# Graph attention scores: one fp32 matmul replaced by three fp32r passes over high and low parts

### Which function is being tuned?

```python
h = relu(layernorm(x))
q, k, v = heads(h @ Wq + bq), heads(h @ Wk + bk), heads(h @ Wv + bv)
scores = einsum('bhqd,bhkd->bhqk', q, k) / sqrt(64)
probs = softmax(scores + where(adj, 0.0, -9e15))
x = x + einsum('bhqk,bhkd->bhqd', probs, v) @ Wf + bf
h = relu(layernorm(x))
x = x + gat(h, adj)      # 12 heads: tanh, leaky relu, softmax over neighbours, elu, sigmoid gate
```

### What was edited?

Q and K are kept as a high and a low fp32r tile. ScalarE writes the high tile where it wrote fp32; VectorE gets six new operations in an iteration, one for each Q and K slot, that subtract the high tile from the projection in PSUM (bias added) to give the low tile. The projection's bank is free only after that. The factor 1/8 of the queries moves into the high and low weights of Wq, at set-up. A unit's two fp32 matmuls become six fp32r matmuls, and the two mask matmuls come after all six. A last line makes a DMA scratch area smaller.

```diff
-    qT, kT, v_sb = sb("qT", [P, KC, W]), sb("kT", [P, KC, W]), sb("v_sb", [P, T, H])
+    qT_hi, qT_lo = sb("qT_hi", [P, KC, W], F32R), sb("qT_lo", [P, KC, W], F32R)
+    kT_hi, kT_lo = sb("kT_hi", [P, KC, W], F32R), sb("kT_lo", [P, KC, W], F32R)
+    v_sb = sb("v_sb", [P, T, H])
...
-            "A": (lo_done, k + 1), "Q": (q_done, k + 1), "K": (k_done, k + 1), "V": (v_done, k + 1),
+            "A": (lo_done, k + 1), "Q": (qlo_done, k + 1), "K": (klo_done, k + 1), "V": (v_done, k + 1),
...
-                pe.wait_ge(q_done.sem, q_done.upto(p0, KC))
-                pe.wait_ge(k_done.sem, k_done.upto(p0, KC))
+                pe.wait_ge(qlo_done.sem, qlo_done.upto(p0, KC))
+                pe.wait_ge(klo_done.sem, klo_done.upto(p0, KC))
                 pe.wait_ge(mask_done.sem, mask_done.upto(p0, 1))
+            keys = slice(g * NODES, (g + 1) * NODES)
             for q in range(2):
                 t = 2 * g + q
                 o_q = o[:, q * NODES:(q + 1) * NODES]
-                nc.tensor.matmul(o_q, qT[rows, c, seg(t)], kT[rows, c, g * NODES:(g + 1) * NODES], start=True, stop=False)
-                last = nc.tensor.matmul(o_q, ident_b[:, :], mask[:, t, :], start=False, stop=True)
+                nc.tensor.matmul(o_q, qT_hi[rows, c, seg(t)], kT_hi[rows, c, keys], start=q == 0, stop=False, skip_group_check=True)
+                nc.tensor.matmul(o_q, qT_hi[rows, c, seg(t)], kT_lo[rows, c, keys], start=False, stop=False, skip_group_check=True)
+                nc.tensor.matmul(o_q, qT_lo[rows, c, seg(t)], kT_hi[rows, c, keys], start=False, stop=False, skip_group_check=True)
+            for q in range(2):
+                last = nc.tensor.matmul(o[:, q * NODES:(q + 1) * NODES], ident_b[:, :], mask[:, 2 * g + q, :],
+                                        start=False, stop=q == 1, skip_group_check=True)
             last.then_inc(use0.sem, 1)
...
+        def project_low(what, k):
+
+            o = bank_of(what, k)
+            if what == "Q":
+                dve.wait_ge(q_done.sem, q_done.upto(p0, k + 1))
+                nc.vector.scalar_tensor_tensor(qT_lo[:, k, :], o[:, :], bq8_c[:, k:k + 1], qT_hi[:, k, :].bitcast(F32),
+                                               ALU.add, ALU.subtract).then_inc(qlo_done.sem, 1)
+            else:
+                dve.wait_ge(k_done.sem, k_done.upto(p0, k + 1))
+                nc.vector.scalar_tensor_tensor(kT_lo[:, k, :], o[:, :], bk_c[:, k:k + 1], kT_hi[:, k, :].bitcast(F32),
+                                               ALU.add, ALU.subtract).then_inc(klo_done.sem, 1)
...
+            if p0 is not None and 0 <= slot - 1 < 2 * KC:
+                project_low(*PROJECTIONS[slot - 1])
             if p2 is not None and EARLY + 2 + slot < UNITS:
                 neighbours(EARLY + 2 + slot, p2)
...
-                    nc.scalar.activation(qT[:, k, :], o[:, :], ACT.Identity, bias=bq8_c[:, k:k + 1],
-                                         scale=float(HD) ** -0.5).then_inc(q_done.sem, 1)
+                    nc.scalar.activation(qT_hi[:, k, :], o[:, :], ACT.Identity, bias=bq8_c[:, k:k + 1]).then_inc(q_done.sem, 1)
                 elif what == "K":
-                    nc.scalar.activation(kT[:, k, :], o[:, :], ACT.Identity, bias=bk_c[:, k:k + 1]).then_inc(k_done.sem, 1)
+                    nc.scalar.activation(kT_hi[:, k, :], o[:, :], ACT.Identity, bias=bk_c[:, k:k + 1]).then_inc(k_done.sem, 1)
```

More of the change, by code:

```diff
@@ L236, in graph_layers @@
     q_done, k_done, v_done = sig("q_done", KC), sig("k_done", KC), sig("v_done", T)
+    qlo_done, klo_done = sig("qlo_done", KC), sig("klo_done", KC)
     max_done, exp_done, rinv_done = sig("max_done", UNITS), sig("exp_done", 2 * UNITS), sig("rinv_done", UNITS)
@@ L542, in tensor_body, with w_scale @@
                 output(t, range(KC)).then_inc(use0.sem, 1)
+    def w_scale(n):
+        return float(HD) ** -0.5 if w_names[n] == "Wq" else 1.0
     def weights_low(first, end):
@@ L548, in weights_low @@
             nc.vector.wait_ge(w_hi_done.sem, n + 1)
-            nc.vector.tensor_tensor(w_lo[w_names[n]][:, :, :], stage[n], w_hi[w_names[n]][:, :, :].bitcast(F32),
-                                    ALU.subtract).then_inc(w_lo_done.sem, 1)
+            nc.vector.scalar_tensor_tensor(w_lo[w_names[n]][:, :, :], stage[n], w_scale(n), w_hi[w_names[n]][:, :, :].bitcast(F32),
+                                           ALU.mult, ALU.subtract).then_inc(w_lo_done.sem, 1)
     def vector_body(dve, pn, p0, p1, p2):
@@ L784, in weights_high @@
             nc.scalar.wait_ge(w_in[n].sem, 16)
-            nc.scalar.activation(w_hi[w_names[n]][:, :, :], stage[n], ACT.Copy).then_inc(w_hi_done.sem, 1)
+            nc.scalar.activation(w_hi[w_names[n]][:, :, :], stage[n], ACT.Copy, scale=w_scale(n)).then_inc(w_hi_done.sem, 1)
     def scalar_body(act, pn, p0, p1, p2):
@@ L1142 @@
     }
-    nc = bacc.Bacc("TRN2", target_bir_lowering=False, num_devices=1)
+    nc = bacc.Bacc("TRN2", target_bir_lowering=False, num_devices=1, dynamic_dma_scratch_size=2048)
     arrays, args = {}, []
```

### Where does the old version spend its time?

How to read it: one execution, slowest core, us unless ns; L and a number is a source line. 1 busy time by engine, 2 the same in 40 slices (tenths; PEclk the granted TensorE clock), 3 DMA queues, 4 the chain that set the end, 5 groups by cost and what they waited for, 6 DMA issues and landing times.

```text
span 1851.8 us, 35395 instructions
## 1 busy us (share of the span) xinstructions
PE 1643.0 (89%) x12064; PEld 1213.1 (66%) x12064; DVE 1251.6 (68%) x3112; ACT 932.2 (50%) x2183; POOL 731.1 (39%) x813
## 2 busy tenths in 40 slices
PE   5998999899898998999999899998999899899734
PEld 4575857668586675857667585775857667585634
DVE  3446857668586766857677685766858668675857
ACT  3655454545546455453555546355553645546231
POOL 4123525335243353524335243443615335243344
PEclk9997979979799998979989898997979979898967
DMA  4000100001000010100001000010100001000000
GB/s 137 1 23 1 41 0 22 21 1 40 0 20 20 0 40 0 40 0 19 20 0 40 0 28 11 0 40 0 40 0 20 20 0 40 0 9 12 1 17 18
DMA packets 37645, 34.28 MB, mean 19 GB/s; under 512 B 18400, under 2 KB 37600, under 8 KB 37600
## 3 DMA queue, kind: packets, MB, share of 16 engines
q1 hardware_dynamic: 37600, 33.71, 6.0%
HBM read 21.12 MB, written 12.58 MB: 18 GB/s over the span
## 4 chain that ended last, share of the span: by engine, by line
issue 40%; PE 30%; POOL 16%; DVE 11%; ACT 1%; DMA 1%; POOLq 0%; SPq 0%; DVEq 0%; ACTq 0%
PE bank L405 7%; PE bank L336 5%; PE bank L338 4%; PE bank L337 4%; POOL part L936 3%; POOL hy L991 2%; PE bank L432 2%; POOL X L1000 2%; PE bank L406 2%; POOL G L1008 2%; POOL xb L971 2%; DVE h L625 2%; PE bank L387 2%; PE bank L417 2%; DVE Mp L577 2%
## 5 line engine op out<-in xcount | busy, mean ns | idle before, releaser
L577 DVE SCALAR_TENSOR_TENSOR Mp<-bank,d_neg,adj_n 128x256 bf16<-128x256 f32 x768 | 315.5, 474 | 30.9 <-PE bank L356 30.7
L405 PE MATMUL bank<-kT,qT 64*128 64x256 f32 x768 | 306.3, 483 | 19.1 <-DVE hT_lo L687 19.1
L701 DVE TENSOR_REDUCE nmax<-bank 128x2 f32<-128x512 f32 x192 | 132.2, 688 | 218.9 <-PE bank L406 218.7
L865 ACT ACTIVATE probs<-bank,nmax 128x256 f32<-128x256 f32 x384 | 178.1, 470 | 194.1 <-DVE nmax L701 194.0
L432 PE MATMUL bank<-probsT,v_sb 128*64 128x256 f32 x768 | 205.5, 464 | 51.9 <-DVE hT_lo L635 51.9
L1000 POOL TENSOR_TENSOR X<-G,X 128x792 bf16<-128x792 f32 x64 | 109.3, 1708 | 337.2 <-ACT X L896 337.2
L387 PEld LDWEIGHTS bank<-X,Mp 128*128 128x128 bf16 x4608 | 173.1, 103 | 42.4 <-issue 32.3
L405 PEld LDWEIGHTS bank<-kT,qT 64*128 64x128 f32 x768 | 128.4, 209 | 110.1 <-issue 62.4
L387 PE MATMUL bank<-X,Mp 128*128 128x66 bf16 x4608 | 190.2, 202 | 7.0 <-DVE Mp L577 7.0
L417 PE MATMUL bank<-ident,probs 128*128 128x128 f32 x768 | 147.0, 325 | 51.7 <-ACT probs L865 50.9
L432 PEld LDWEIGHTS bank<-probsT,v_sb 128*64 128x64 f32 x768 | 88.4, 159 | 124.3 <-issue 105.9
(11 more groups left out here) (142 smaller groups left out, 3929.9 us busy)
## 6 DMA issues: line engine op xcount, KB each, us to landing
x_sb<-in_x SPq DMA_DIRECT2D x16, 768.0 KB, 4.7
out<-hy SPq DMA_DIRECT2D x32, 384.0 KB, 2.4
adj_u<-in_adj SPq DMA_DIRECT2D x16, 128.0 KB, 4.5
adjT_u<-in_adjT SPq DMA_DIRECT2D x16, 128.0 KB, 2.5
y<-in_Wq SPq DMA_DIRECT2D x1, 576.0 KB, 6.0
hr<-in_Wk SPq DMA_DIRECT2D x1, 576.0 KB, 9.9
hy<-in_Wv SPq DMA_DIRECT2D x1, 576.0 KB, 9.9
gl<-in_Wf SPq DMA_DIRECT2D x1, 576.0 KB, 10.8
```

The costliest lines, as they stand in the source:

```text
L405: nc.tensor.matmul(o_q, qT[rows, c, seg(t)], kT[rows, c, g * NODES:(g + 1) * NODES], start=True, stop=False)
L577: last = nc.vector.scalar_tensor_tensor(Mp[:, n % 2, k, j, :], o[:, k * NODES:(k + 1) * NODES], d_neg[:, t, head + k:head + k + 1], adj_n[ ...
L701: nc.vector.tensor_reduce(nmax[:, s % 4, :], o[:, :].rearrange("p (q k) -> p q k", q=2), AX.X, ALU.max, negate=True).then_inc(max_done.sem, 1)
L865: nc.scalar.activation(probs[:, s % 4, q, :], o[:, q * NODES:(q + 1) * NODES], ACT.Exp, bias=nmax[:, s % 4, q:q + 1], accum_out=rsum[:, s ...
```

### How fast was the old version?

| what | value |
| --- | --- |
| time, median of 3 runs | 1832.18 us (1828.8 to 1842.79) |
| the profiled execution, its span | 1851.8 us |
| PE busy / PEld busy | 1643.0 us (89%) / 1213.1 us (66%) |
| DVE busy / ACT busy / POOL busy | 1251.6 us (68%) / 932.2 us (50%) / 731.1 us (39%) |
| score matmuls (L405), 768 records for 384 products | 306.3 us busy |
| mask matmuls (L406), 384 | 116.8 us busy |
| the maximum of one unit (L701, DVE, 128x512 from PSUM), mean | 688 ns |

### Faster or slower?

The kernel now needs 2.0% more time.

The changed kernel takes 1869.15 us (median of 4 executions, 1864.45 to 1872.58), beside 1830.49 us for the kernel before: a ratio of 1.0201, 95% interval 1.0160 to 1.0243. It is 2% slower.

A forecast was written before the change was run, and what follows sets the result against it. TensorE, busy 89% of the span, was taken to set the pace. Savings of 2.2 and 2 us less 1 us for VectorE gave about 3 us in each of 16 iterations, near 48 us: 1785 us, between 1740 and 1830.

The forecast's parts named there:

- the sum itself: Over the whole loop: savings less VectorE's charge make about 3 us in each of 16 iterations, near 48 us.
- The strongest way to the other side: Saved time only lengthens both waits, clock stays low, VectorE delays second layer's inputs 2 us an iteration: about 1860 us.
- A unit's scores: TensorE's scores for one unit: six fp32r passes and two masks take 1.05 us instead of 1.59, saving 0.54 us.
- the first units: Before the wait for the probabilities: four units' savings count, 2.2 us an iteration, as the first four steps start the chain.
- The next four: The four units after the first four, before the wait for the probabilities: their savings only lengthen that wait.
- Behind it: After the wait for the probabilities, at lowered clock: of about 3.3 us saved 2 count, since VectorE ends the second wait.
- The VectorE operations: Six new operations of 0.69 us, 4.1 us an iteration, mostly fit VectorE's idle time; 1 us is charged.

### Why was the prediction wrong, and what in it held?

The prediction was 1785 us, about 2.5% faster than before, between 1740 and 1830. The kernel took 1869 us, a ratio of 1.020 (1.016 to 1.024).

**The cause of the slowdown is that TensorE fetches its loop again on every jump back.** TensorE's program grew by 144 instructions ahead of the loop and 48 in it. Counted with the 56 instructions that seem to stand ahead of the program on the chip, the loop came to lie in 8 blocks of 256 instructions instead of 7. Then 133 packets of 256 instructions came over the instruction queue instead of 24, and at each of the 12 jumps TensorE stood still twice, for 2.1 and 2.8 us on average, each time until 2.4 to 3.0 us after such a packet had started. It did the transposes behind that at a lowered clock (0.50 of full speed; 2.82 us of them, where 0.60 and 1.09 us had done). With the loop unchanged but moved by 80 instructions at the program's front, the changed kernel took 1784.4 us and fetched 25 packets. The kernel before, moved by 128 instructions so that its loop lies in 8 blocks, took 1923.3 us (1.050 times its time) and fetched 132. So the fetches cost 85 us in the changed kernel, 7.1 us a jump: 85 us of loss over a gain of some 50.

The Trainium skill, page "Runtime: NRT & Kernel Launch", section "Instruction fetch mechanics", says that TensorE's instruction memory holds 128 KiB, that is 2048 instructions, refilled in blocks of 256, and that a taken branch to a place outside the window in hand forces a fetch. The packets of 16.4 KB and the stops behind the jump agree with that. A loop in 7 blocks isn't fetched again at all (24 or 25 packets for the whole run), so the window of two pages that the section also speaks of isn't what TensorE showed here.

**The step that failed** was the sum itself: "Net about 3 us in each of 16 iterations" counted engines, waits and clock, and had no term for the instructions, which cost 7.1 us at each of 12 jumps. The strongest way to the other side (longer waits, a lower clock, VectorE late by 2 us) named the wrong mechanism too; that its 1860 us lie near the 1869 is luck. The page before had the hint: an instruction queue with 24 packets for the whole run, about the program once through (6236 instructions, 24.4 blocks). A change that puts more instructions into a loop can alter that.

**The rest of the sum held in its total, in part by luck.** Without the fetches the change took 1784.4 us, 50 us less than the kernel before beside it, where 48 were forecast; but terms were off both ways. By the starts of the same matmuls in TensorE's timeline over the loop's 12 whole iterations (medians, us; "moved" is the changed kernel moved by 80 instructions):

```
stretch, by first matmul                    before   changed   changed, moved
Q products -> scores of unit 0               27.4      28.8       28.8
-> end of the wait for probabilities         35.8      35.2       33.8
-> end of the wait for the context    25.5 or 28.5      21.3       21.3
-> output products                            9.1      10.0       10.1
-> Q products of the next iteration          11.7      17.6       11.7
```

- A unit's scores were to fall from 1.59 to 1.05 us, a saving of 0.54. Up to the same kind of work they fell from 1.59 to 1.14 us, or from 1.51 to 1.06: 0.45 us.
- Of the first units, 2.2 us were to count; 2.0 did (35.8 to 33.8). The next four were only to lengthen the wait for the probabilities. TensorE's idle time ahead of those transposes rose from 51.7 to 85.7 us, 2.1 us an iteration.
- Behind it, 2 us were to count. It was more: 21.3 us where it had been about 25.5 in six of the 12 iterations and 28.5 in the others, less 1.0 in the next stretch, so about 3.2 or 6.2. The granted clock of this stretch goes with it: 0.75 and 0.67 before, 0.82 with the change. Why it rose isn't shown. The profiled execution of the kernel before (1851.8 us) was longer than the median, so the times bear out less than these rows.
- The VectorE operations were charged 1 us. They lengthen the Q-to-scores stretch by 1.4 us; without them, and so without the low terms of the scores, the moved change took 1756.1 us, 28 us less, or 1.8 us an iteration. So a larger gain behind the wait and a larger charge for VectorE partly cancel.
- Not seen: where the saved time of a unit comes from. With each mask behind its own passes the moved change took 1827.6 us, 0.3% under the kernel before, and a unit 1.35 us instead of 1.51. Three fp32r passes alone save 0.16 us of the 0.45; putting both masks behind all six passes saves the other 0.29, and made nearly all of the net gain (43 of 50 us).

The fetches cost 7.1 us a jump, and the turn of the loop shows 5.9 of it (17.6 less 11.7). The rest, about 1.4 us (35.2 less 33.8), is a lowered clock in the first step behind the projections. From the first unit's scores to the second's, in the changed kernel and in the moved one (length, busy time of PE, PEld, DVE, ACT, POOL, granted clock, DMA):

```profile
1566.26:1572.17 5.91, 5.91 (x26) 5.51 (x27) 3.78 (x8) 1.78 (x6) 4.11 (x7) 0.71 0.27 86
1382.21:1386.61 4.40, 4.40 (x26) 4.01 (x26) 3.63 (x7) 0.62 (x3) 3.46 (x6) 1.00 0.04 14
```

Both had waited 1.7 us for the low part just before. In the 11 iterations with this wait behind a jump, the first step ran at a lowered clock in all 11 in the changed kernel and in one in the moved one. Why the clock falls there, some 35 us behind a late turn, stays open.

### What carries over to other kernels?

Count instructions when a change puts more of them into a long loop, and read the instruction queue's packets in both profiles: if they jump from "the program once" to several for each iteration, and the engine waits for "issue" at the loop's start, the loop no longer stays at hand. Move the loop by some do-nothing instructions ahead of it before judging the change: here the same loop took 1784 or 1869 us by its place alone. And group matmuls of one type and shape: here a bf16 mask behind each three fp32r passes, instead of both masks behind all six, cost 0.29 us a unit, more than the 0.16 us that the passes alone saved.

### What did the runs show of the hardware that was not expected?

- A loop of 1584 or 1632 instructions on TensorE ran without another fetch when it lay in 7 blocks of 256, and was fetched whole (9 packets of 16.4 KB) on each jump when it lay in 8 (blocks counted with the inferred 56 instructions ahead of the program); the cost was 7.1 us a jump in the changed kernel, and 7.4 in the kernel before (89 us over 12 jumps).
- The second of the two stops behind a jump is tied to a word of the program: it stood ahead of the first transpose in one kernel and ahead of the sixth in the other, at words 3530 and 3528 of their programs. In the changed kernel each stop ended 2.4 to 3.0 us after a packet of the instruction queue had started.
- Around the bf16 masks of 128 rows 0.20 to 0.22 us go by from start to start, between fp32r passes of 256 columns and 64 rows 0.12.
- The length of a wait didn't decide the clock behind it: after the same 1.72 to 1.74 us ahead of the scores, the first step ran at a lowered clock (half speed, 1.2 GHz, for part of it or all) in 11 of 11 iterations of the changed kernel and in one of 11 of the same kernel moved by 80 instructions.
